# A transformer layer with 16 small heads: one copy of each bf16 part per stack, the feed-forward product at step 3, and a group's last weighing in one piece

### What does this kernel compute?

```python
xn = layernorm(x)                                  # x: 4 x 1024 x 128, f32
q, k, v = split(xn @ W_qkv.T + b_qkv)              # 16 heads of size 8
att = softmax(q @ k.T / sqrt(8)) @ v               # 1024 x 1024 scores per head
h = silu(fp4_linear(xn, w_gate)) * fp4_linear(xn, w_up)      # 352 wide
x = x + att @ W_out.T + b_out + fp4_linear(h, w_down)
# fp4_linear rounds both operands to fp4 in blocks of 16 with their own scales
```

### What was edited?

The stores write every part once, as it becomes ready, and the repetition is moved to the loads: 12 loads a group instead of 4, some of them reading one part for several rows of pairs. The product with the down weights is done at step 3, and the two turns, for the next group's hidden values, at steps 7 and 11; the first group's turns stand ahead of it. The previous group's last step is weighed in one piece (512 columns) behind the first two scores, and ScalarE evacuates `obank` behind two exponentials instead of four. GpSimd's rounding of the hidden values moves a little earlier, and VectorE's order at the end of the first stage changes. The last group has no turns.

```diff
-QPART = [0, 0, 1, 1, 0, 2]
-KPART = [0, 1, 0, 1, 2, 0]
+QPART = [0, 0, 0, 1, 1, 2]
+KPART = [0, 1, 2, 0, 1, 0]
+RUNS = ((0, 3, 0, 0), (3, 2, 1, 0), (5, 1, 2, 0))
...
-                for qk, order in enumerate((QPART, KPART)):
-                    sp.wait_ge(part3, c * 2 + qk + 1)
-                    for j, part in enumerate(order):
-                        dst = stacks_dram[qk, half, b * (2 * GB):(b + 1) * (2 * GB), HS * j:HS * (j + 1), :]
+                for part, ready in enumerate((part1, part2, part3)):
+                    for qk in range(2):
+                        sp.wait_ge(ready, c * 2 + qk + 1)
+                        dst = stacks_dram[qk, b * (2 * GB):(b + 1) * (2 * GB), HS * part:HS * (part + 1), :, half, :]
                         sp.dma_start(dst, qk_p[:, half, qk, part, :]).then_inc(parts_out[half], 16)
...
                 for p in range(2):
-                    for qk, dst in enumerate((qst, kst)):
-                        sp.dma_start(dst[64 * p:64 * p + KROWS, par, :, :, :],
-                                     stacks_dram[qk, :, G * 2 + p, :, :].rearrange("h r t -> r h t")).then_inc(stacks_in, 16)
+                    for first, n, qpart, kpart in RUNS:
+                        row, rows = 64 * p + first * HS, n * HS
+                        src = stacks_dram[0, G * 2 + p, qpart * HS:(qpart + 1) * HS, :, :, :].rearrange("r i h t -> r (i h t)")
+                        if n > 1:
+                            src = src.unsqueeze(0).to_broadcast([n, HS, 4 * CW])
+                        sp.dma_start(qst[row:row + rows, par, :, :, :], src).then_inc(stacks_in, 16)
+                        src = stacks_dram[1, G * 2 + p, kpart * HS:(kpart + n) * HS, :, :, :].rearrange("r i h t -> r (i h t)")
+                        sp.dma_start(kst[row:row + rows, par, :, :, :], src).then_inc(stacks_in, 16)
...
             # GpSimd, group
                 if not last:
-                    round_h(G + 1)
                     restore_h(G + 1)
...
                 if G + 2 < GROUPS:
                     split_h(G + 2)
+                    round_h(G + 2)
...
             # VectorE, end of the first stage
-            maxima(0, 0, 0, 2)
-            gate(CHUNKS - 1, 0)
-            maxima(0, 0, 2, 3)
             h_maxima(0)
-            gate(CHUNKS - 1, 1)
-            maxima(0, 0, 3, 4)
+            maxima(0, 0, 0, 1)
+            h_inverses(0)
+            maxima(0, 0, 1, 2)
+            for k in range(CT):
+                gate(CHUNKS - 1, k)
+                maxima(0, 0, 2 + k, 3 + k)
             h_maxima(1)
...
             # ScalarE, group
-                    exps(G, s)
                     if s == 0 and not first:
+                        exps(G, s, (0, 1))
                         evacuate(G - 1)
+                        exps(G, s, (2, 3))
+                    else:
+                        exps(G, s)
...
             # TensorE, group: step 3 holds the product, steps 7 and 11 the turns
-                if n < 2:
-                    for j, (f0, rows) in enumerate(FT):
-                        m = nc.tensor.transpose(dst[0:rows, j * P:(j + 1) * P],
-                                                hq[:, 2 * par + n, f0:f0 + rows], ident[:, :])
-                else:
+                if n == 0:
                     for t in range(2):
                         for j, (f0, rows) in enumerate(FT):
                             m = nc.tensor.matmul(dst[:, t * P:(t + 1) * P], hqT[0:rows, t, j * P:(j + 1) * P],
                                                  wdT[0:rows, j, :], start=(j == 0), stop=(j == 2))
+                else:
+                    m = turn_h(dst, 2 * (1 - par) + n - 1)
                 m.then_inc(score_psum, 1)
...
-                        if s == 1:
-
-                            for piece in range(2 * part):
-                                weigh(G, par, s - 1, piece)
-                        elif s > 0:
+                        if s > 0:
                             weigh(G, par, s - 1, part)
-                        elif not first:
-                            weigh(G - 1, 1 - par, STEPS - 1, part)
-                    if s in JOB_STEPS:
+                        elif not first and part == 0:
+                            weigh(G - 1, 1 - par, STEPS - 1, 0, whole=True)
+                    if s in jobs(G):
                         ffn_job(G, par, s, tiles)
```

More of the change, by code:

```diff
@@ L52 @@
 PSLOTS = 4
-STACK_DMAS = 4
+STACK_DMAS = 12
 KEEP = 2
@@ L72, in wait, with jobs, entry @@
         eng.wait_ge(sem, value)
-def entry(s, j):
-    return s * HG + j + sum(t < s for t in JOB_STEPS)
+def jobs(G):
+    return JOB_STEPS if G < GROUPS - 1 else JOB_STEPS[:1]
+def entry(G, s, j):
+    return s * HG + j + sum(t < s for t in jobs(G))
 def build(nc, x, wqkv, bqk_in, bv_in, wout, bout, wgate, wup, wdown, out):
@@ L82, in build @@
     out_t = out.rearrange("b (n p) c -> p (b n) c", p=P)
-    stacks_dram = nc.dram_tensor("stacks_dram", (2, 2, 2 * GROUPS, KROWS, 2 * CW), BF16).ap()
+    stacks_dram = nc.dram_tensor("stacks_dram", (2, 2 * GROUPS, PARTS * HS, 2, 2, CW), BF16).ap()
     o_dram = nc.dram_tensor("o_dram", (GROUPS, P, T), F32).ap()
@@ L206, in build @@
         score_psum, probs_ready, pv_done, o_evac, vg_ready = sem("score_psum"), sem("probs_ready"), sem("pv_done"), sem("o_evac"), sem("vg_ready")
-        tail_evac = sem("tail_evac")
+        tail_evac, first_turned, first_copied = sem("tail_evac"), sem("first_turned"), sem("first_copied")
         o_out, den_in, rden_ready, rden_out = sem("o_out"), sem("den_in"), sem("rden_ready"), sem("rden_out")
@@ L214, in ring @@
         def ring(G, e):
-            at = e - entry(LATE, 0)
+            at = e - entry(GROUPS - 1, LATE, 0)
             if G < GROUPS - 1 or at < 0:
@@ L220, in ring @@
                 return mxbank[1][:, 512:1024]
-            return bank[(G * ENTRIES + entry(LATE, 0) + at % 4) % 3]
+            return bank[(G * ENTRIES + entry(GROUPS - 1, LATE, 0) + at % 4) % 3]
         def dens(half, n):
@@ L351, in max_rows @@
                     src = rowmax_dram[half, :, 8 * p:8 * p + 8, :].rearrange("j n t -> j (n t)")
-                    sp.dma_start(qst[64 * p + KROWS:64 * p + SROWS, par, half, :, :], src).then_inc(qrow_in, 16)
+                    sp.dma_start(qst[64 * p + KROWS:64 * p + SROWS, par, :, half, :], src).then_inc(qrow_in, 16)
             def store_sums(G):
@@ L419, in _ @@
             for half in range(2):
-                sp.wait_ge(parts_out[half], 2 * NPAIR * 16)
+                sp.wait_ge(parts_out[half], 2 * PARTS * 16)
             load_stacks(0, 0)
@@ L425, in _ @@
             for half in range(2):
-                sp.wait_ge(parts_out[half], B * (2 * NPAIR * 16))
+                sp.wait_ge(parts_out[half], B * (2 * PARTS * 16))
             max_rows(0, 0, 0)
@@ L537, in add_ffn @@
             def add_ffn(G):
-                pool.wait_ge(probs_ready, G * ENTRIES + entry(JOB_STEPS[-1], HG) + 1)
+                pool.wait_ge(probs_ready, G * ENTRIES + entry(G, JOB_STEPS[0], HG) + 1)
                 pool.wait_ge(bias_added, G + 1)
@@ L589, in _ @@
                     round_down()
-            for u in range(2):
-                scales_h(u)
+            scales_h(0)
             split_h(0)
+            scales_h(1)
             pool.wait_ge(vg_zero, 1)
@@ L599, in _ @@
             split_h(1)
+            round_h(1)
             for G in range(GROUPS):
@@ L814, in group @@
                     maxima(G + 1, 1, 0, 2 * (LEAD - BT))
-            maxima(0, 0, 0, 2)
-            gate(CHUNKS - 1, 0)
-            maxima(0, 0, 2, 3)
             h_maxima(0)
-            gate(CHUNKS - 1, 1)
-            maxima(0, 0, 3, 4)
-            h_maxima(1)
[L824 to L829, removed]
+            maxima(0, 0, 0, 1)
[4 more added lines that the diff above has]
+                maxima(0, 0, 2 + k, 3 + k)
+            h_maxima(1)
+            maxima(0, 0, 6, 11)
+            h_inverses(1)
+            maxima(0, 0, 11, 16)
             turn_maxima(0, 0)
@@ L925, in first_parts @@
                     act.wait_ge(qk_psum, c * 2 + qk + 1)
-                    wait(act, parts_out[c % 2], c // 2 * (2 * NPAIR * 16))
+                    wait(act, parts_out[c % 2], c // 2 * (2 * PARTS * 16))
                     nc.scalar.activation(qk_p[:, c % 2, qk, 0, :], (bank[1], obank)[qk][:, :], ACT.Identity,
@@ L980, in _, with exps @@
                 gate(c, 3)
-            def exps(G, s):
-                for j in range(HG):
-                    e = entry(s, j)
+            def exps(G, s, heads=range(HG)):
+                for j in heads:
+                    e = entry(G, s, j)
                     act.wait_ge(score_psum, G * ENTRIES + (e + 1))
@@ L992, in ffn_job @@
             def ffn_job(G, par, s):
-                e, n = entry(s, HG), JOB_STEPS.index(s)
+                e, n = entry(G, s, HG), JOB_STEPS.index(s)
                 act.wait_ge(score_psum, G * ENTRIES + (e + 1))
-                if n < 2:
```

(44 more changed lines are left out.)

### What did one profiled run look like?

One profiled execution on the slowest core, in us unless ns is written; L12 is line 12 of the kernel. 1 busy time (PEld: TensorE's weight loads), 2 busy tenths in 40 slices (PEclk: granted clock), 3 DMA queues, 4 the chain that ended last, 5 costly groups with the idle time before them and its releaser, 6 DMA issues.

```text
span 780.6 us, 17034 instructions
## 1 busy us (share of the span) xinstructions
PE 724.5 (93%) x6755; PEld 239.9 (31%) x6757; DVE 716.4 (92%) x813; ACT 639.5 (82%) x1224; POOL 356.3 (46%) x467
## 2 busy tenths in 40 slices
PE   2787898899999999999999999999999999999997
PEld 1554541232323232323232323232323232323244
DVE  6977789999999999999999999999999999999953
ACT  2656540799999999999999999999999999999983
POOL 3142328564646464646464646464646464645100
PEclk9899999999999999999999999999999999999998
DMA  5046342203030303030303230302032303030331
GB/s 155 20 145 190 122 133 80 43 3 69 7 68 6 68 6 68 7 68 5 69 5 68 60 69 6 68 6 68 6 69 59 69 5 69 6 68 6 83 97 55
DMA packets 52815, 44.37 MB, mean 57 GB/s; under 512 B 20064, under 2 KB 41840, under 8 KB 52736
## 3 DMA queue, kind: packets, MB, share of 16 engines
q1 hardware_dynamic: 52736, 43.29, 22.7%
HBM read 20.14 MB, written 23.09 MB: 55 GB/s over the span
## 4 chain that ended last, share of the span: by engine, by line
PE 54%; DVE 37%; SPq 3%; DMA 2%; issue 2%; ACT 2%; POOL 0%; ACTq 0%; DVEq 0%
DVE mx L784 29%; PE obank L1200 23%; PE mxbank L1122 22%; PE bank L1177 3%; SPq L333 2%; PE bank L1172 2%; DMA stacks_dram<-qk_p 2%; DVE amax_h L741 2%; PE bank L1157 1%; PE mxbank L1235 1%; DVE stats L610 1%; DMA x_all<-in_x 1%; PE mxbank L1092 1%; DVE h_all L734 1%; DVE late L726 1%
## 5 line engine op out<-in xcount | busy, mean ns | idle before, releaser
L784 DVE TENSOR_REDUCE mx<-mxbank 128x1 f32<-128x1024 f32 x512 | 586.2, 1210 | 17.3 <-PE mxbank L1122 16.0
L989 ACT ACTIVATE probs<-bank 128x512 f32<-128x512 f32 x1013 | 547.3, 598 | 24.6 <-PE bank L1157 15.5
L1122 PE MATMUL mxbank<-kst,qst 48*128 48x512 bf16 x1024 | 307.8, 381 | 16.0 <-DVE mx L784 14.0
L1200 PE MATMUL obank<-probs,v_g 128*32 128x256 f32 (+1 forms) x4000 | 321.2, 396 | 0.0
L1157 PE MATMUL bank<-qst,kst 51*128 51x512 bf16 x1013 | 306.1, 381 | 0.2
L1200 PEld LDWEIGHTS obank<-probs,v_g 128*32 128x32 f32 x4000 | 80.5, 108 | 202.4 <-issue 114.6
L1122 PEld LDWEIGHTS mxbank<-kst,qst 48*128 48x128 bf16 x1024 | 56.5, 94 | 218.4 <-DVE mx L784 170.4
L557 POOL TENSOR_TENSOR mrow<-mxT,zero 128x32 bf16<-128x32 f32 x32 | 8.0, 251 | 238.0 <-DVE mxT L792 238.0
L462 POOL TENSOR_SCALAR late<-late 128x704 f32<-128x704 f32 x96 | 72.5, 778 | 2.7
L1157 PEld LDWEIGHTS bank<-qst,kst 51*128 51x128 bf16 x1013 | 57.9, 94 | 13.8 <-ACT probs L989 12.3
L280 POOL TENSOR_TENSOR qk_p<-late,qk_p 128x512 bf16<-128x512 f32 x16 | 24.9, 1572 | 69.1 <-DVE probs L264 66.2
(11 more groups left out here) (135 smaller groups left out, 519.2 us busy)
## 6 DMA issues: line engine op xcount, KB each, us to landing
stacks_dram<-qk_p SPq DMA_DIRECT2D x96, 128.0 KB
qst<-stacks_dram SPq DMA_DIRECT2D x32, 192.0 KB, 4.1
kst<-stacks_dram SPq DMA_DIRECT2D x32, 192.0 KB, 4.6
o_dram<-o_e SPq DMA_DIRECT2D x15, 256.0 KB, 3.3
o_dram<-o_e SPq DMA_DIRECT2D x15, 224.0 KB, 3.8
x_all<-in_x SPq DMA_DIRECT2D x4, 512.0 KB, 6.0
out_y<-h_all SPq DMA_DIRECT2D x7, 256.0 KB, 2.3
rowmax_dram<-mrow SPq DMA_DIRECT2D x96, 8.0 KB
```

What stands on the lines that cost most here:

```text
L784: nc.vector.tensor_reduce(mx[:, half, col:col + 1], mxbank[n % 2][:, :], AX_X, ALU.max).then_inc(max_read, 1)
L989: nc.scalar.activation(probs[:, slot(G, s), order(G, s)[j], :], ring(G, e)[:, :], ACT.Exp, scale=SCALE).then_inc(probs_ready, 1)
L1122: m = nc.tensor.matmul(mxbank[n % 2][:, s * 512:(s + 1) * 512], qst[64 * p:64 * p + KROWS, par, half, i, t * P:(t + 1) * P], kst[64 * p:64 ...
L1200: m = nc.tensor.matmul(obank[32 * k:32 * k + 32, cols], v_g[:, par, i:i + 2, :].rearrange("p a b -> p (a b)"), probs[:, slot(G, s), k, col ...
```

### What were the times without the change?

| what | value |
|---|---|
| time, median of 3 runs (range) | 785.51 us (785.03 to 798.0) |
| profiled execution, its time and span | 782.35 us, 780.6 us |
| busy: PE, DVE, ACT, POOL | 724.5, 716.4, 639.5, 356.3 us |
| L784 reductions to row maxima, DVE | 512 of 1210 ns, 586.2 us busy |
| stores L333 of the bf16 parts | 96 of 128 KB |
| loads L339 of the stacks, issue to landing | 64 of 192 KB, median 4.1 and 4.6 us |
| one group, 327.05 to 366.14 us (39.09 us): busy PE, DVE, ACT, POOL | 38.17, 38.05, 36.03, 20.04 us |
| first row scores of group 0 | at 109.32 us |

### What happened to the run time?

Change in run time: -0.96%.

The changed kernel takes 776.34 us (median of 4 runs, 775.29 to 791.01) against 785.27 us before (784.09 to 798.0); the ratio is 0.9904, 95% interval 0.9879 to 0.9928, so about 1% faster. The profiled execution took 775.29 us, its span is 773.5 us against 780.6 us; that of the kernel before was a quick one (782.35 us), so the two traces show 7.1 us of the 8.9 us between the medians.

The account below looks back on a forecast made before the run. The prediction took waits for stores to hold back the first stage and VectorE to bound the groups. Its sum: 785.5 - 12 (first stage) + 2 (groups) - 1 (last group without turns) = 774.5 us, range 766 to 784.

Parts of the forecast that it names:

- 12 us for this part: First stage: halved stores, started at the first part, remove 12 us of ScalarE's 17.0 us of waits for stores.
- The term for the groups: Groups: the product moved to step 3 only moves VectorE's idle gap; near 39.2 us a group, 2 us over the kernel.
- the earlier evacuation trades one short wait of TensorE for another: Groups: evacuating earlier swaps one short TensorE wait for another; no time was put on it in the sum.
- VectorE is the bound: Groups: VectorE sets the pace, busy 38.05 us of 39.09 and idle 1.04 us.
- The end: Last group: having no turns gives back 1 us.
- The strongest way to the other side: Groups: 12 loads land behind step 4, 1 us late for 15 groups; with the stores' gain halved, 795 us.

### Why was the prediction right, and where its terms were off?

The main cause of the 1% is the first stage. Storing each bf16 part once, from the first part on, took ScalarE's waits for stores from 17.0 us to 1.9 us, and the first row scores came 12.1 us earlier (109.32 to 97.21 us). With this part of the change alone the kernel took 776.5 us in the one execution that can be compared, 6.0 us less than the kernel before on the same chip; with it put back and all the rest kept, it took 788.2 and 790.1 us, slower than the kernel before (some 3 us of this by a lower granted clock at group 0). The prediction counted 12 us for this part and gave 774.5 us for the total with a range of 766 to 784; the measured 776.3 us lies in it. The mechanism was right: the waits for stores set the pace of the first stage, and the one wait that is left (1.9 us) stands behind the 12 loads that SyncE issues ahead of chunk 2's stores. The size was a judgement, not a sum: of the 15.1 us of waits that went, other engines' chains took back some 3 us, as the prediction said in words, since an iteration without a wait now takes 8.1 to 9.6 us and not always the 9.07 us of before. That it met 12.1 us so closely is partly luck: in the five kernels with single stores the first row scores came 10.8 to 12.8 us earlier than in the trace of before.

Two losses stood in no term. The reciprocal of the hidden values' scales was moved ahead in VectorE's order, where GpSimd has not served it yet: VectorE waits 1.90 us, and all four kernels with the new order whose clock was 1.00 there need 24.2 us from the first row scores to the first turn of maxima, both without it 22.9 us. Then, at the start of group 0, TensorE waits 1.20 us for ScalarE's table load and the granted clock falls to 0.50; with that gap filled with matmuls the clock stayed at 1.00 and group 0's first half took 20.6 us instead of 22.4 us. Together the ledger puts them at 2.9 us. The fall of the clock is not owed to the new order of jobs alone: with only the stores and loads changed it came as well, for some 3 us, and group 0's first half took 1.05 us longer than before. With the groups' loss, which was larger than predicted, these terms are why the kernel gained less than the predicted 11 us; the wide range covered them.

The term for the groups had the right sign and the right mechanism for one half. Moving the product from step 11 to step 3 only moves VectorE's idle time: 0.83 us at step 3 (predicted 0.9) and 0.19 us at step 7 (predicted 0.25), instead of 0.75 us at step 11. With the order of jobs alone the period rose by 0.13 us, which is the predicted 2 us over the kernel (39.22 against 39.09 us, with 4 loads or with 12). The step that failed is "the earlier evacuation trades one short wait of TensorE for another", which was put at nothing: it costs 0.11 us a group. ScalarE takes the third and fourth exponential of a group's first step behind the evacuation, so TensorE, at the weighing that needs them, waits 0.2 us for ScalarE in each group, a wait that no kernel with the old boundary has; from step 0 to step 2 the row scores take 5.08 us instead of 4.97. It is this boundary, and not the new order of jobs, that leaves TensorE as the pace of the groups (70 to 73% of the chain of waits in every kernel with it; 36 and 41% with the new order of jobs and the old boundary), so that the prediction's "VectorE is the bound" stopped being true for most of a group. Together the groups lost 3.5 us, not 2. The end brought 1.4 us, not 1: two turns less, and a clock of 1.00 in the last microseconds against 0.65.

The strongest way to the other side that the prediction named, 12 loads that land behind step 4, was real, and the full change hides it. With the stores and 12 loads alone, the product still at step 11, TensorE waits in 14 groups at step 4, where the next group's row scores begin to read them, and the period is 39.36 us instead of 39.09. The product at step 3 costs TensorE 1.06 us more there than a turn does, and in just that time the loads land. So the new place of the product loses 0.13 us against the old kernel and wins 0.14 us (39.36 to 39.22) once there are 12 loads. The Trainium skill, DMA: Bandwidth & Descriptors, section "Rules for kernel authors", says to issue a DMA early, compute, and wait on its semaphore late; the traces agree: with a turn ahead of step 4, TensorE's weight loads wait 6.3 us and its matmuls 2.5 us for the loads over the groups, and with the longer product there 0.3 us in all.

Not settled: why the clock falls over group 0's first steps in some kernels and not in others, and for how long; one trace of each cannot tell the kernel from chance. Nor is it settled how much of the time at the end is the clock and how much the two turns less: from the last turn of maxima to the end of the span the three kernels that keep those turns took 42.6 to 42.7 us, the changed one 41.3 us, and the four others without them 41.6 to 42.0 us. Whether the whole change gains more than the single stores and 12 loads alone is open too, since only one execution of the latter can be compared.

### What carries over to other kernels?

Where a copy is needed several times, store it once and repeat it in the load, if the store is waited for and the load is not; then look at what the larger number of loads does to the step that first reads them. A longer job put just ahead of the first reader of a late transfer can be free: judge the places of jobs and the number of transfers together, since each alone can lose. Work moved ahead of an engine's exponentials or products delays whoever needs them next, so ask of every engine in the loop what it now waits for. An early place in an engine's order is only good if the other engine's part of the chain is early too.

### What did the runs show of the hardware?

A wait of TensorE of 1.20 us, with one of 0.30 us just before it, was followed by a granted clock of 0.50 (the 1.2 GHz level) from 132.6 to 139 us, in a stretch where TensorE was otherwise busy; in the kernel before a gap of 1.42 us at the same place, behind steady extra matmuls, left the clock at 1.00 (2.4 GHz). With the 1.20 us filled it stayed at 1.00 too. But with only the stores and loads changed, a gap of 1.33 us behind the same extra matmuls, with gaps of 0.23, 0.25 and 0.40 us after it, was followed by 0.50 from 136 to 138 us. So a gap of this length can be followed by the lower level or not. The Trainium skill, TensorE: Matmul & The Clock Gate, section "What's actually happening", says that the gate follows how busy the array has been lately, between two levels. The two levels are those of the rows.

SyncE's time for one load goes by its shape: in the trace after 0.63 to 0.76 us for the query loads that repeat a part, 0.41 to 0.45 for the key loads of 24 and 16 rows, 0.29 to 0.33 for those of 8 rows, against 0.32 to 1.11 us for the 48-row loads before, 0.43 us in most. The twelve loads of a group took SyncE from 328.60 to 334.78 us, 6.2 us, where four took it from 336.94 to 339.35 us, 2.4 us, for the same 192 rows.
